# Masks of the first four steps spread by TensorE, the other routing tables turned inside the first body

## The edit

The one-hot rows are written straight into the table ck. For the first four steps, one transpose of 16 columns gives the masks of 64 tokens, ACT copies them as f16 (doubled), and 16 matmuls with a pattern of ones (pick, made by POOL from the identity) spread each of the 16 rows over the 128 partitions of PSUM; DVE multiplies the inputs by these. The rest of the table is turned in the first body, a quarter ahead of it and one each at its steps 2, 4 and 6; SyncE stores a quarter to DRAM when it is there. The hidden matmuls of step 0 are left out, since its hidden state is zero. Three warm-up matmuls stand ahead of the first transpose in place of behind the last. The low halves of experts 4 to 7 (and 3) and the high halves of experts 6 and 7 are made at other places of the second round, and three memsets go from DVE to POOL.

```diff
+        spare = mix[:, :, :].rearrange("p e n -> p (e n)")[0:16, sum(sizes.values()) + EXPERTS * GATES:].bitcast(F16)
+        pick = spare[:, 0:16 * P].rearrange("k (n m) -> k n m", n=16)
+        early = spare[:, 16 * P:16 * P + EARLY * PATCHES]
+        spread = quads[1][:, 2:4, :].rearrange("p j (n c) -> p (j n) c", c=EARLY * PATCHES)
...
-            store_routing(1)
             sp.wait_ge(pair["scr_stored"][0], 32)
             for half in range(2):
-                load_masks(half, half)
-            for half in range(2):
                 load_weights(half, half)
-            store_routing(2)
-            store_routing(3)
-            for z in range(STREAMS):
-                sp.wait_ge(pair["scr_stored"][z], 32 * ROUNDS)
             def steps(j, first, last):
                 for u in range(0, UNROLL, 4):
@@ -240,7 +238,14 @@
                     sp.wait_ge(pair["hc_done"][1], s + 4 + 2)
                     sp.sem_inc(S["passed"])
                     load_weights(n + 1, 1)
-                if not first:
+                    if first and u == 0:
+                        store_routing(1)
+                if first:
+                    for n in range(2, NSUPER):
+                        store_routing(n)
+                    for z in range(STREAMS):
+                        sp.wait_ge(pair["scr_stored"][z], 32 * ROUNDS)
+                else:
                     store_tile(j - 1, j + 1)
...
+            def turn_routing(n, bank):
+                for t in range(ROW_TILES):
+                    m = pe.transpose(tiles(1, bank)[t][0:4 * EXPERTS, :], ck[:, n * ROW_TILES + t, :], ident)
+                m.then_inc(pair["ck_tr"][n % STREAMS], 1)
+            warm_up(1, 0, 3)
+            pe.wait_ge(S["hot_ready"], 1)
+            pe.transpose(tiles(1, 0)[0][0:16, :], ck[:, 0, 16:32], ident).then_inc(S["hot_tr"], 1)
+            pe.wait_ge(S["pick_ready"], 1)
+            pe.wait_ge(S["early_ready"], 1)
+            for n in range(16):
+                m = pe.matmul(spread[:, n, :], pick[:, n, :], early, start=True, stop=True)
+            m.then_inc(S["spread_ready"], 1)
             pe.wait_ge(S["ck_ready"], 1)
-            for n in range(NSUPER):
-                z, bank = n % STREAMS, 2 + n // STREAMS
-                for t in range(ROW_TILES):
-                    m = pe.transpose(tiles(z, bank)[t][0:4 * EXPERTS, :], ck[:, n * ROW_TILES + t, :], ident)
-                m.then_inc(pair["ck_tr"][z], 1)
-
-            warm_up(1, 0, 3)
+            turn_routing(0, 1)
...
-            def from_inputs(g, s, par, passes=range(3)):
+            def from_inputs(g, s, par, passes=range(3), alone=False):
                 pe.wait_ge(S["xm_ready"], s + 1)
                 for n in passes:
                     part, w = ((0, IN_HI), (0, IN_LO), (1, IN_HI))[n]
                     for q in range(4):
                         e = 4 * g + q
-                        pe.matmul(gates(g, par)[32 * q:32 * q + 32], xm[:, par, part, 32 * e:32 * e + 32],
-                                  w16[:, e, w, :], start=n == 0, stop=False)
+                        m = pe.matmul(gates(g, par)[32 * q:32 * q + 32], xm[:, par, part, 32 * e:32 * e + 32],
+                                      w16[:, e, w, :], start=n == 0, stop=alone and n == 2)
+                if alone:
+                    m.then_inc(pair["gates_ready"][g], 1)
...
-                pe.wait_ge(pair["ckT_ready"][z], ROUNDS)
-            from_inputs(0, 0, 0)
-            from_inputs(1, 0, 0)
-            from_hidden(0, 0, 0)
+            from_inputs(0, 0, 0, alone=True)
+            from_inputs(1, 0, 0, alone=True)
...
-                    from_hidden(1, s, par)
+                    if not first or u > 0:
+                        from_hidden(1, s, par)
                     if not end:
                         from_inputs(0, s + 1, 1 - par, (2,))
                     turn(0, s)
+                    if first and u in (2, 4, 6):
+                        if u == 6:
+                            pe.wait_ge(pair["ckT_ready"][1], 1)
+                        turn_routing(u // 2, 2 + u // 2 % 2)
...
+                    if w == 0:
+                        if last:
+                            weights_high(6, 2)
+                        else:
+                            embedding(0, i + 1)
...
-                if last:
-                    weights_high(6, 2)
-                else:
+                if not last:
...
+            act.wait_ge(S["hot_tr"], 1)
+            act.activation(early, quads[1][0:16, 0, 0:EARLY * PATCHES], ACT.Copy, scale=2.0).then_inc(S["early_ready"], 1)
+            def copy_weights(n, bank):
+                act.wait_ge(pair["ck_tr"][n % STREAMS], n // STREAMS + 1)
+                act.activation(ckT[:, n * SUPER:(n + 1) * SUPER], quads[1][0:32, bank, :], ACT.Copy)
+            def copy_masks(n, bank):
+                act.activation(maskT[0:32, n * SUPER:(n + 1) * SUPER], quads[1][0:32, bank, :], ACT.Copy, scale=2.0
+                               ).then_inc(pair["ckT_ready"][n % STREAMS], 1)
+            copy_weights(0, 1)
...
+                    if first and u == 0:
+                        copy_masks(0, 1)
...
+                    if first and u >= 2:
+                        (copy_masks if u % 2 else copy_weights)(u // 2, 2 + u // 2 % 2)
...
+                if last:
+                    weights_low(3, 1)
...
-                    weights_low(3, 1)
+                    weights_low(4, 1)
                 for z in range(STREAMS):
                     heads, own = head_parts(z)
+                    if last and z == 1:
+                        weights_low(5, 2)
...
-                if not last:
+                if last:
+                    weights_low(7, 1)
...
-                chain(dve.tensor_tensor(lg[:, hot], lg[:, SCORE], cols(2), ALU.is_equal))
+                chain(dve.tensor_tensor(choice(n, 16), lg[:, SCORE], cols(2), ALU.is_equal))
...
+            dve.sem_inc(S["hot_ready"])
             dve.tensor_tensor(rt[:, 6, :], rt[:, 1, :], rt[:, 0, :], ALU.subtract).then_inc(S["gap_ready"], 1)
-
-            def choice(k, rows):
-                return ck[:, :, rows:rows + 16].rearrange("p t (e k) -> p t e k", k=2)[:, :, :, k]
-
-            for k, hot in enumerate((FIRST, SECOND)):
-                chain(dve.tensor_copy(choice(k, 16), lg[:, hot]))
...
-            weights_low(4, 4)
             for z in range(STREAMS):
                 dve.wait_ge(pair["xT_lo"][z], ROUNDS)
-            dve.memset(gt[:, :, 4 * P:], 0.0).then_inc(S["zeroed"], 1)
-            dve.memset(prod[:, 0, 0:P], 0.0).then_inc(S["y_ready"], 1)
-            dve.memset(yT, 0.0).then_inc(S["yT_ready"], 1)
...
+            def early_input(s, par):
+                dve.wait_ge(S["spread_ready"], 1)
+                x_s = xT[0:BIAS_ROW, :, s * PATCHES:(s + 1) * PATCHES].unsqueeze(2).to_broadcast(
+                    [BIAS_ROW, 2, 16, PATCHES])
+                m_s = spread[0:BIAS_ROW, :, s * PATCHES:(s + 1) * PATCHES].unsqueeze(1).to_broadcast(
+                    [BIAS_ROW, 2, 16, PATCHES])
+                dve.tensor_tensor(xm[0:BIAS_ROW, par, :, :].rearrange("p a (k b) -> p a k b", b=PATCHES), x_s, m_s,
+                                  ALU.mult).then_inc(S["xm_ready"], 1)
...
-            masked_input(0, 0, 0, 0, 16)
-            masked_input(1, 1, 0, 1, 16)
+            early_input(0, 0)
+            early_input(1, 1)
...
+                    if first and u < EARLY - 2:
+                        early_input(s + 2, par)
+                    elif u < UNROLL - 2 or not last:
                         n = u // 2 + 1
-                        masked_input(s + 2, par, n % 2, par, j * (16 * UNROLL // 4) + (n // 2 + 1) * 16)
+                        masked_input(s + 2, par, n % 2, par, j * (16 * UNROLL // 4) + n // 2 * 16)
...
+            pool.wait_ge(S["const_in"], 16)
+            pool.tensor_copy(pick, ident[0:16, 0:16].unsqueeze(2).to_broadcast([16, 16, P])).then_inc(S["pick_ready"], 1)
...
+            pool.wait_ge(pair["embedded"][0], ROUNDS)
+            pool.memset(gt[:, :, 4 * P:], 0.0).then_inc(S["zeroed"], 1)
+            pool.memset(prod[:, 0, 0:P], 0.0).then_inc(S["y_ready"], 1)
+            pool.wait_ge(pair["h1_tr"][0], ROUNDS)
+            pool.memset(yT, 0.0).then_inc(S["yT_ready"], 1)
```

More of the change, by code:

```diff
@@ L37 @@
 BIAS_ROW = P - 1
+EARLY = 4
 SEQ = EXPERTS * TOPK * PATCHES
@@ L133, in vit_moe_lstm_kernel @@
         maskT = work[0:2 * SEQ // PATCHES, 55 * P:63 * P].bitcast(F16)
-        lg = work[:, 63 * P:68 * P].rearrange("p (n t e) -> p n t e", n=5, t=TILES)
+        lg = work[:, 63 * P:66 * P].rearrange("p (n t e) -> p n t e", n=3, t=TILES)
         scr_c = nc.dram_tensor("scr_c", [IMAGES, 16, PATCHES], F32).ap()
@@ L141, in vit_moe_lstm_kernel @@
             cell_ready sum_ready sums_ready power_done scale_ready high_ready w_low ones_ready passed dve_done routed gap_ready gexp_ready ck_ready zeroed xT_ready
-            xm_ready yT_psum yT_ready y_psum y_ready y_out""".split()
```

(38 more changed lines are left out.)

## The program it belongs to

```python
h = tokens(x, tok_w, tok_b)                       # 128 images x 16 tokens x 128
h = h + attention(layernorm(h), qkv_w, proj_w, proj_b)
# mixture: the sequence runs over the 128 images, the batch is the 16 tokens
logits = flat_x @ router_w + router_b             # flat_x = layernorm(h)
top_vals, top_idx = top_k(logits, 2)
rw = softmax(top_vals)
mask = (top_idx.T[:, None, :] == arange(8)[None, :, None])
expert_x = mask[..., None] * flat_x               # for each choice k and expert e
# each (k, e): an LSTM over the 128 steps, zero input where the token is not routed to e
gates = xt @ Wi + h @ Wh + b                      # i, f, g, o
c = sigmoid(f) * c + sigmoid(i) * tanh(g)
h = sigmoid(o) * tanh(c)
y = einsum('ken,nk,keno->no', mask, rw, h @ Wo + bo)
```

## Where the time went without the edit

| what | value |
|---|---|
| time, median of 3 runs | 679.11 us (673.38 to 680.35) |
| the profiled execution, its own time | 679.73 us |
| its span in the trace | 677.9 us |
| granted TensorE clock, mean | 0.943 of full speed |
| PE busy | 618.1 us (91%) |
| DVE busy | 514.2 us (76%) |
| ACT busy | 301.9 us (45%) |
| POOL busy | 228.7 us (34%) |

### Its profile

The page is one execution under the profiler, slowest core; times in us unless marked ns, Lnnn a source line. Parts: engine busy times, 40 slices in busy tenths (PEclk is TensorE's granted clock), DMA queues, the critical chain, the costliest instruction groups (busy, mean ns, idle before and its releaser), DMA issues.

```text
span 677.9 us, 22153 instructions
## 1 busy us (share of the span) xinstructions
PE 618.1 (91%) x8262; PEld 288.3 (43%) x8262; DVE 514.2 (76%) x1696; ACT 301.9 (45%) x878; POOL 228.7 (34%) x544
## 2 busy tenths in 40 slices
PE   6495793849999999999999999999999999999997
PEld 2252452534344444444444444444444444444443
DVE  0768687776878788788787787878787788787775
ACT  1133663414444444545444444444444545444442
POOL 1450000000544343434343444434343434343443
PEclk9887676768999999999999999999999999999998
DMA  8940000003111122111111111111112111111110
GB/s 297 382 146 1 2 0 2 3 0 67 49 49 55 52 58 55 46 50 46 50 46 54 61 55 50 46 50 53 51 57 55 46 50 46 50 46 55 63 47 9
DMA packets 34189, 40.77 MB, mean 60 GB/s; under 512 B 7256, under 2 KB 19816, under 8 KB 34160
## 3 DMA queue, kind: packets, MB, share of 16 engines
q1 hardware_dynamic: 34160, 40.37, 19.1%
HBM read 39.12 MB, written 1.25 MB: 60 GB/s over the span
## 4 chain that ended last, share of the span: by engine, by line
PE 83%; DVE 10%; issue 3%; ACT 2%; DMA 2%; POOL 0%; SPq 0%; DVEq 0%; POOLq 0%
PE quad L394 27%; PE quad L381 26%; PE quad L402 10%; PE quad L429 5%; PE quad L404 4%; PE quad L270 2%; PE quad L277 1%; DVE mix L675 1%; DVE work L680 1%; PE quad L337 1%; DVE work L675 1%; DVE mix L680 1%; PE quad L427 1%; PE quad L344 1%; DVE bn L699 1%
## 5 line engine op out<-in xcount | busy, mean ns | idle before, releaser
L394 PE MATMUL quad<-w,h 128*32 128x512 f16 x3072 | 241.2, 382 | 0.5 <-DVE h L878 0.4
L967 POOL TENSOR_TENSOR hc<-work 128x128 f32<-128x128 f32 x256 | 125.0, 488 | 336.7 <-issue 176.2
L381 PE MATMUL quad<-w,xm 128*32 128x512 f16 x3072 | 233.6, 381 | 1.7 <-DVE xm L887 1.7
L572 ACT ACTIVATE work<-quad 128x384 f32<-128x384 f32 (+1 forms) x512 | 182.1, 382 | 102.6 <-PE quad L394 102.6
L849 DVE SCALAR_TENSOR_TENSOR work<-work 128x256 f32<-128x256 f32 x256 | 117.3, 458 | 46.9 <-ACT work L572 46.8
L577 ACT ACTIVATE work<-quad 128x128 f32<-128x128 f32 x256 | 71.1, 278 | 168.1 <-PE quad L404 157.3
L394 PEld LDWEIGHTS quad<-w,h 128*32 128x32 f16 x3072 | 70.9, 94 | 125.5 <-DVE h L866 48.7
L972 POOL TENSOR_TENSOR mix<-hc 128x64 f32 (+1 forms) x256 | 83.7, 327 | 44.9 <-POOL hc L967 43.4
L878 DVE TENSOR_TENSOR h<-work,h 128x128 f16<-128x128 f32 x256 | 75.8, 296 | 27.1 <-DVE work L873 0.5
L381 PEld LDWEIGHTS quad<-w,xm 128*32 128x32 f16 x3072 | 67.2, 95 | 62.9 <-DVE xm L887 24.4
L866 DVE SCALAR_TENSOR_TENSOR h<-quad,work 128x128 f16<-128x128 f32 x256 | 73.0, 285 | 25.6 <-ACT work L577 15.7
(11 more groups left out here) (139 smaller groups left out, 357.1 us busy)
## 6 DMA issues: line engine op xcount, KB each, us to landing
work<-scr_c SPq DMA_DIRECT2D x64, 256.0 KB, 3.1
work<-scr_m SPq DMA_DIRECT2D x64, 128.0 KB, 3.0
work<-in_patches_dram SPq DMA_DIRECT2D x4, 768.0 KB, 10.2
mix<-in_patches_dram SPq DMA_DIRECT2D x4, 768.0 KB, 10.6
w<-in_w_in_dram SPq DMA_DIRECT2D x1, 2048.0 KB, 13.1
mix<-in_w_in_dram SPq DMA_DIRECT2D x1, 2048.0 KB, 17.7
w<-in_w_hid_dram SPq DMA_DIRECT2D x1, 2048.0 KB, 19.9
out_dram<-h SPq DMA_DIRECT2D x16, 64.0 KB, 2.7
```

What stands on the lines that cost most here:

```text
L381: pe.matmul(gates(g, par)[32 * q:32 * q + 32], xm[:, par, part, 32 * e:32 * e + 32], w16[:, e, w, :], start=n == 0, stop=False)
L394: m = pe.matmul(gates(g, par)[32 * q:32 * q + 32], h16[:, 1 - par, part, 32 * e:32 * e + 32], w16[:, e, w, :], start=False, stop=n == 2)
L572: act.activation(gt[:, g, gates], gate_bank[g][par][:, gates], ACT.Tanh, scale=unscaled).then_inc(pair[ready][g], 1)
L967: pool.tensor_tensor(hc[:, cols], hs[:, par, cols], cst_s[:, half, in_half * SEQ + g * HALF:in_half * SEQ + (g + 1) * HALF], ALU.mult).the ...
```

## Expected

The prediction took a serial chain from routing to the first tanh, with no engine full, as the bound. It summed 8.5 - 1.5 - 2 - 1 = 4 us gained, so 675 us, range 669.5 to 680.

## Measured

Change in run time: +0.56%.

The changed kernel takes 682.73 us (median of 20 runs, 678.0 to 685.0), the kernel before 678.6 us (20 runs, 673.38 to 681.75): a ratio of 1.0056, 95% interval 1.0036 to 1.0076. It is slower by about 4 us, where 675 us was forecast. The profiled execution took 683.53 us, its span is 681.7 us, and its mean granted clock is 0.95.

The account below looks back on a forecast made before the run.

Parts of the forecast that it names:

- The gain: From the last choice to the first tanh: first xm done at 152.7 us instead of 160.5, tanh at 154.3, 8.5 us earlier.
- The moved weight halves: Late weight halves move into idle stretches of the second round and should cost nothing there.
- The clock: Low level ends near 157 us; steps starting at 153 may run partly at it: 1.5 us lost.
- The transposes and copies in the first body: 12 of 16 transposes and seven of eight ACT copies now stand between links of the step chain: 2 us.
- the wait for POOL: Steps reach POOL's first weighted state 5 us or more earlier, the weight table no sooner: 1 us more waiting.
- The strongest way to the other side: POOL's start stays at 172.91 us, swallowing gain and clock loss; 2 us of transposes and copies remain: about 681 us.

## Review

### Why the prediction was wrong

In what follows a body is 8 steps of the recurrence; the first body holds the first 8 steps, and 14 bodies of one loop follow it, then the last one.

**The main cause: POOL's first operation of the recurrence came 8.5 us after its last wait, and the earlier steps uncovered that time.** POOL runs an all-reduce near 83 us, and its next TENSOR_TENSOR is the first weighted state of the recurrence. In both kernels its configuration changes only when the waits for the table of weights and for the state of step 0 are over, and POOL then stands still for 6.7 us (before) and 8.3 us (after). DVE needs the result at the third step. Before the change POOL's last wait was for the state of step 0 (165.96 us), and DVE waited 0.57 us. After it the state was there at 160.01 us, but the table landed at 163.85 us, POOL's standstill began only behind it, and DVE waited 5.71 us in the third step. TensorE then fell idle, its clock went down to the low level for some 3.4 us, and the fourth step took 5.05 us in place of 3.80. With a TENSOR_TENSOR of 16 columns on POOL far ahead, in idle time, and nothing else added, the changed kernel took 674.4 us, 0.9955 (0.9926 to 0.9985) of the kernel before, in place of 682.73 us and 1.0056, and its first body 31.84 us in place of 38.48. The Trainium skill (GPSIMD Engine Reference, section Instruction dispatch) says that the first call of freshly loaded code pays about 6 us "with no visible profile instruction". By that page, the trace agrees in kind and is somewhat longer: 6.7 to 8.3 us in the eight kernels profiled. That it is code that is loaded is the page's account; the runs show that the time is paid once, by the first such operation behind the all-reduce, and where.

**The gain was forecast rightly.** Forecast were 4.0 us from the last choice to the first tanh, 8.5 us less than before. Measured were 4.09 us (152.82 to 156.91) in place of 12.57, and 8.48 us less. The parts differ a little: the first xm was to be done at 2.4 us and was begun at 2.38 and done at 3.07 us, and the way from there to the tanh was shorter than taken (1.02 us for 1.6).

**The moved weight halves cost nothing that shows, as forecast.** From the logits of the first round to the last choice it took 62.49 us in place of 62.45. The same stretch varies by more than that between profiles of the same work, so four of each say more: 62.49, 63.27, 61.20 and 61.32 us with the change, 62.45, 61.90, 62.19 and 61.82 us without, which are 62.07 and 62.09 us in the mean.

**The clock was put in the wrong place.** 1.5 us were taken for first steps at the low level. The first steps ran wholly at the full one. The traces of the four kernels with the change have it from 0.35 us ahead of the last choice to 1.2 us behind it, those of the four without 6.8 to 7.9 us behind it. The warm-up matmuls, which now stand ahead of the choices' end and fill what was 5.95 us of idle time, are the likely reason; no run changed them alone. The loss came later, from the idle time that POOL caused.

**The transposes and copies in the first body were sized about rightly.** Forecast were 2 us. With the small operation ahead on POOL in both kernels, the first body takes 31.84 against 30.71 us, 1.1 us more, and the second one 32.74 against 31.76 us, 1.0 us more. Of the latter, 0.58 us are TensorE waiting at the loop's entry for the last copy of the table, as its row in the changed kernel shows, and about 0.2 us are what every later body is longer by:

```profile
195.83 0.62 PE L394 MATMUL quad<-w,xm 128*32 128x512 f16 x8 [0.58 <-ACT work L591]
```

The product from PSUM, 0.68 us in place of 0.42 and twice in the first body, may be part of the 1.1 us; no run shows it alone.

**The step that failed is the wait for POOL, taken as 1 us.** The prediction named DVE's 0.57 us of waiting for POOL, put it down to the round trip of the table of weights, and added 1 us because the steps would reach that place earlier while the table would not. This much of it was right: the table became the later of POOL's two inputs, by 3.84 us (163.85 against 160.01). But alone that costs nothing: with the small operation ahead on POOL the table was 3.73 us later than the state as well, and DVE did not wait. What the prediction lacked is POOL's own time between its last wait and its first operation, 6.9 us before the change and 8.5 us after, which the profile calls "issue" and joins to some 80 to 90 us of idle time. Since it starts only when the table is there, the two stand one behind the other. With the clock behind it, this cost 6.64 us (38.48 less 31.84), of which 0.66 us (31.37 less 30.71) stood in the kernel before; 6.0 us more, where 1 was taken. The strongest way to the other side in the prediction, that POOL's start stays where it is and about 681 us result, is close to what happened, and partly by chance: POOL's start stayed at 172.5 us because the last choice came 2.5 us later and the standstill was 1.6 us longer in this trace.

**The loop bodies got longer, which was not forecast at all.** Their code is the same, yet the 13 bodies behind the first two take 416.03 us in place of 413.32, 2.7 us. TensorE stops for 0.15 us a few instructions behind the jump in the changed kernel. With 12 semaphore increments that nobody waits for ahead of the loop, these stops are gone, the 13 bodies take 414.00 us, and the kernel takes 679.96 us. So 2.0 of the 2.7 us go with the place of TensorE's loop. The rest lies in the second step of each body, 3.94 us in all four kernels with the change and 3.88 us in all four without; why, and why that place is bad, stay open. Moving the loop of the kernel before by 4 or 16 instructions changed nothing (413.24 and 413.28 us).

**The sum.** -8.5 for the masks, +6.0 for POOL's first operation and the clock behind it, +2.1 for transposes, copies and the loop's entry, +2.8 for the later bodies give +2.4 us, against +2.36 us between the two traces. The medians differ by 4.1 us (2.4 to 5.2 by the interval). The rest may lie ahead of the last choice, which ended anywhere between 147.4 and 152.8 us in eight profiled kernels whose work up to the first round's logits hardly differs, or behind the last step, where 9.0 to 10.7 us passed; one profile of each can't show whether 1 or 2 us of that belong to the change.

### What to carry to other kernels

When a change makes a stage start earlier, look at what each engine does first in that stage, at which of its waits ends last, and at the time between that and its first operation: here that time was 6.9 and 8.5 us, and the row showed it only as part of 80 to 90 us put down to "issue". A start that stands at nearly the same time before and after tells nothing by itself; here it was partly chance. On POOL, put a small operation of the kind needed behind a library operation such as the all-reduce, in idle time, so that its first-time cost is paid before the chain arrives; here that turned a loss of 0.6% into a gain of 0.45%. And compare loop bodies whose code did not change: 0.2 us in each took a third of the 8.5 us gained.

### What the runs showed of the hardware

- Behind a PARTITION_ALL_REDUCE, the first TENSOR_TENSOR on POOL starts 6.7 to 8.3 us after the MODIFY_POOL_CONFIG ahead of it (6.70, 8.30, 6.90, 7.52, 6.93, 7.21, 6.98 and 7.30 us in eight kernels). MEMSETs behind the same all-reduce start at once (0.3 us behind its start). The same configuration record at the start of each later body costs nothing: the next operation starts 0.1 us behind it.
- Where the configuration stands in POOL's queue decides whether this time is seen. In the changed kernel POOL was idle from 91 to 164 us, and the MODIFY_POOL_CONFIG came only at 164.20, behind two of the operation's waits (passed at 163.87 and 163.97); the whole 8.3 us followed. The one for the all-reduce stood ahead of its wait: it came at 49.20 us, the wait ended at 83.49, and the all-reduce started at 83.62. No run moved the configuration alone.
- A loop of TensorE whose code is the same took 32.00 us or 31.85 us a body in two kernels that differ only in 12 semaphore increments ahead of it; with the slow one, TensorE stopped for 0.15 us behind the third weight load of the body and again some 16 instructions further on.
- TensorE was idle for 5.2 us up to 173.72 us, and its clock was at the low level from 173.27 to 176.68 us, 3.4 us.
